# GpSimd copies half of the duplicated rows between its block sends, and a tile's places ahead of each tile store

**Profile.** How to read it: one execution, slowest core, us unless ns; L and a number is a source line. 1 busy time by engine, 2 the same in 40 slices (tenths; PEclk the granted TensorE clock), 3 DMA queues, 4 the chain that set the end, 5 groups by cost and what they waited for, 6 DMA issues and landing times.

```text
span 409.2 us, 10395 instructions
## 1 busy us (share of the span) xinstructions
PE 354.0 (86%) x2765; PEld 270.0 (66%) x2765; DVE 269.1 (66%) x1133; ACT 244.2 (60%) x743; POOL 190.7 (47%) x273
## 2 busy tenths in 40 slices
PE   4999989899999955899999996499987779999960
PEld 4676756577777634889999995155573557777740
DVE  4566878788888884676565556568558436555662
ACT  2599989699999943556565563358765124444420
POOL 5422245244453346544545555216737506666660
PEclk9999999899999985999999999589999999999995
DMA  7605999799999025667866672421101122232255
GB/s 154 103 16 194 386 275 237 173 221 223 212 199 206 16 67 141 174 161 193 220 165 194 170 192 90 130 75 36 58 27 54 44 50 76 80 83 79 85 172 155
DMA packets 61073, 57.16 MB, mean 140 GB/s; under 512 B 6042, under 2 KB 49703, under 8 KB 60768
## 3 DMA queue, kind: packets, MB, share of 16 engines
q1 hardware_dynamic: 56288, 48.10, 46.6%
q0 software_dynamic: 4736, 8.47, 6.4%
HBM read 36.12 MB, written 21.73 MB: 141 GB/s over the span
## 4 chain that ended last, share of the span: by engine, by line
PE 53%; DVE 12%; issue 11%; DMA 10%; ACT 5%; POOL 4%; SPq 3%; POOLq 1%; DVEq 0%; ACTq 0%
PE bank L767 7%; PE bank L896 6%; PE bank L778 6%; PE bank L901 6%; PE bank L792 4%; POOL layer_outputs L744 3%; DMA xfT<-in_xfT_dram 3%; PE bank L1103 3%; PE bank L1023 3%; DMA layer_outputs<-w_all 2%; DVE mx L1411 2%; DMA qexp<-layer_outputs 2%; PE bank L821 1%; SPq L548 1%; PE bank L979 1%
## 5 line engine op out<-in xcount | busy, mean ns | idle before, releaser
L1215 ACT ACTIVATE hT<-bank,w 128x128 f32<-128x128 f32 x176 | 50.8, 368 | 40.3 <-PE bank L896 39.3
L1151 ACT ACTIVATE ps<-bank,ntop 128x128 f32<-128x128 f32 x256 | 71.6, 385 | 3.1 <-DVE ntop L1412 3.0
L744 POOL DMA_INDIRECT layer_outputs<-w_all x40 | 39.7, 992 | 36.2 <-issue 19.3
L1411 DVE TENSOR_REDUCE mx<-bank 128x4 f32<-128x512 f32 x64 | 43.9, 685 | 16.4 <-PE bank L767 16.1
L896 PE MATMUL bank<-xT,w 128*128 128x128 f32 x352 | 48.9, 283 | 2.8 <-issue 1.5
L896 PEld LDWEIGHTS bank<-xT,w 128*128 128x128 f32 x352 | 44.2, 197 | 4.6 <-issue 4.5
L1160 ACT ACTIVATE pT<-bank 128x512 f32<-128x512 f32 x64 | 39.4, 616 | 8.6 <-PE bank L778 8.6
L778 PE MATMUL bank<-ident,ps 128*128 128x128 f32 x256 | 42.1, 288 | 1.2 <-ACT ps L1151 1.1
L732 POOL DMA_INDIRECT layer_rows<-rows_all,places x32 | 30.8, 964 | 24.0 <-DVE rows_all L1789 10.0
L767 PE MATMUL bank<-qexp 64*128 64x256 f32 x256 | 38.4, 421 | 0.1
L778 PEld LDWEIGHTS bank<-ident,ps 128*128 128x128 f32 x256 | 28.2, 143 | 15.1 <-ACT ps L1151 7.5
(11 more groups left out here) (329 smaller groups left out, 806.7 us busy)
## 6 DMA issues: line engine op xcount, KB each, us to landing
w<-in_L_ffn_w_dram SPq DMA_DIRECT2D x44, 258.0 KB, 2.9
layer_rows<-fill SPq DMA_DIRECT2D x10, 910.0 KB
w_all<-in_L_ffn_w_dram SPq DMA_DIRECT2D x24, 256.0 KB, 5.3
qexp<-layer_outputs SPq DMA_DIRECT2D x8, 512.0 KB, 4.1
xt<-layer_rows SPq DMA_DIRECT2D x45, 65.0 KB
w_all<-layer_rows SPq DMA_DIRECT2D x40, 65.0 KB, 1.9
xfT<-in_xfT_dram SPq DMA_DIRECT2D x16, 128.0 KB
layer_rows<-fill SPq DMA_DIRECT2D x1, 1560.0 KB, 11.1
```

Of the source, the lines that this page charges most:

```text
L744: g.indirect_dma_start(ys1_dram, bass.IndirectOffsetOnAxis(ap=xt1[r][:, P:P + 1].bitcast(U32), axis=0), yb1[r][:, :], None, bounds_check=Y ...
L1151: m = s.activation(ps[g % 2][:, t, :], psA[g][:, t * P:(t + 1) * P], ACT.Exp, bias=ntop[:, h:h + 1])
L1215: s.activation(hT[r % 2][:, c, :], banks[c][:, 0:P], ACT.Gelu, bias=w1[r][:, F0 + c:F0 + c + 1]).then_inc(gelu_done, 1)
L1411: cm.link(v.tensor_reduce(ofg(mx), view, AX_X, ALU.max, negate=True))
```

**Starting point.**

| what | value |
|---|---|
| median of 3 runs | 412.17 us (411.99 to 414.49) |
| profiled execution, own time | 411.02 us |
| span of the profile | 409.2 us |
| granted TensorE clock, mean | 0.95 |
| busy PE / DVE / ACT / POOL | 354.0 / 269.1 / 244.2 / 190.7 us |
| block sends, L732 | 32, 30.8 us busy, 964 ns each; issue to landing 2.3 us |
| tile stores, L744 | 40, 39.7 us busy, 992 ns each; issue to landing 2.3 us |
| tile loads, L576, issue to landing | 1.9 us |
| writes of `rows_all` by ScalarE, L1261 | 8, 593 ns median |
| multiply by GpSimd, 128x256, L668 | 611 ns |

**Computes.**

```python
# L1_cond_ref: pooled = masked softmax over one score per token, times hidden, / count
# L1_ffn_ref, 8 experts, 2 picks, F = 176
logits = x @ gate_w.T
topk_w, topk_i = top_k(softmax(logits), 2)
topk_w = topk_w / (topk_w.sum(-1) + 1e-20) * 2.5
g = silu(einsum('td,edf->etf', x, w_gate)) * einsum('td,edf->etf', x, w_up)
y = einsum('te,etd->td', combine(topk_w, topk_i), einsum('etf,efd->etd', g, w_down))
out = y + swiglu_shared(x)
```

**Change tried.** ScalarE writes only the first slot of `rows_all` (one activation a block instead of two). GpSimd fills the second slot: in front of each of a batch's two sends it copies half of the batch's 128 features (128 partitions x 64), and it waits for both halves in front of the second send. In the tile loop GpSimd copies the tile's places, 128x1, into a small buffer of their own, and waits for that copy in front of the store, which now reads its places there. Ahead of the copy it waits for the tile's load and for the store that last used the buffer.

```diff
+        places_of1 = [sb(f"places_of1_{r}", [P, 1], U32) for r in range(RING1)]
+        places_copied = sem("places_copied")
+        row_doubled = sem("row_doubled")
                 for t in range(BLK):
                     b = BLK * k + t
                     for s in range(2):
+                        half = slice(s * (P // 2), (s + 1) * (P // 2))
+                        g.tensor_copy(rows[1][:, b, half], rows[0][:, b, half]).then_inc(row_doubled, 1)
+                        if s == 1:
+                            pool.wait_ge(row_doubled, 2 * (b + 1))
                         g.indirect_dma_start(xs1_dram, bass.IndirectOffsetOnAxis(ap=places1[:, b, s:s + 1], axis=0),
                                              rows[s][:, b, :], None).then_inc(rows_sent, 16)
...
             for j in range(TILES1):
                 r = j % RING1
+                pool.wait_ge(xt1_in[r], 16 * (j // RING1 + 1))
+                atleast(pool, y1_sent[r], 16 * (j // RING1))
+                g.tensor_copy(places_of1[r][:, :], xt1[r][:, P:P + 1].bitcast(U32)).then_inc(places_copied, 1)
                 pool.wait_ge(yb1_ready, j + 1)
-                pool.wait_ge(xt1_in[r], 16 * (j // RING1 + 1))
-                g.indirect_dma_start(ys1_dram, bass.IndirectOffsetOnAxis(ap=xt1[r][:, P:P + 1].bitcast(U32), axis=0),
+                pool.wait_ge(places_copied, j + 1)
+                g.indirect_dma_start(ys1_dram, bass.IndirectOffsetOnAxis(ap=places_of1[r][:, 0:1], axis=0),
                                      yb1[r][:, :], None, bounds_check=YS1, oob_is_err=False).then_inc(y1_sent[r], 16)
...
             def keep_rows(k):
                 act.wait_ge(ro_in_ps, k + 1)
-                for r in rows:
-                    m = s.activation(r[:, BLK * k:BLK * (k + 1), 0:P], ps_rows[k % 2][:, :].rearrange("p (b d) -> p b d", b=BLK), ACT.Identity)
-                m.then_inc(ro_ready, 1)
+                s.activation(rows[0][:, BLK * k:BLK * (k + 1), 0:P], ps_rows[k % 2][:, :].rearrange("p (b d) -> p b d", b=BLK), ACT.Identity).then_inc(ro_ready, 1)
```

**Estimate beforehand.** The prediction took the block sends to bound the tile loop's start and GpSimd, at 2.02 us a store, to pace the loop: 412.2 + 5 (later start) + 16.5 (loop), near 433.5 us, range 424 to 440 us.

**After the run.** Run time went up by 5.0%.

| | before | changed |
|---|---|---|
| median, 10 runs each | 412.19 us | 433.27 us (431.25 to 436.07) |
| ratio to before, 95% interval | | 1.0501 [1.0467, 1.0535] |
| profiled execution: own time / span | 411.02 / 409.2 us | 435.09 / 433.3 us |
| first tile store starts | 336.34 us | 341.58 us |
| last tile store starts | 398.60 us | 422.95 us |

The kernel is 5.0% slower, 21.1 us by the medians. The two profiled executions lie 24.1 us apart; their own times happen to lie on the outer sides of the two medians.

The account below looks back on a forecast made before the run.

Parts of the forecast that it names:

- this sum: Tile loop: store 0.98, copy 0.19, gap 0.85, in all 2.02 us a store on GpSimd; 16.5 us more over the loop.
- strongest counter-argument: Tile loop and sends: store prepared while the copy runs, copies vanish, dropped ScalarE writes bring blocks forward; 411.5 us, not slower.
- The term that was mis-sized: the sends: Block sends: a pair takes near 3.3 us instead of 2.52 us; 6.3 us over eight pairs, about 0.8 us for two blocks.
- The 0.54 us: Block sends: gap of 0.54 us in place of 0.30 us where a send waits for a copy.
- the range's high end: Upper end of the range, 440 us: adds slower matmuls after the longer idle time.

**Why the prediction was right, and where its sizes were off.**

The prediction was 433.5 us, with a range of 424 to 440 us; measured were 433.27 us, 1.0501 [1.0467, 1.0535] times the time before.

**The main cause: GpSimd became the pacer of the tile loop.** With a copy of the tile's places, and a wait for it, ahead of every store, one turn of GpSimd takes 0.98 us of store, 0.19 us of copy and a gap of 0.83 us; 2.01 us, where TensorE needs 1.52 us a tile. The prediction took exactly this sum (2.02 us) from the first layer's loop, which has the same shape, and forecast 16.5 us. With only the tile loop's part of the change the kernel took 1.0409 [1.0306, 1.0512] times the time before, which is 16.9 us (20.6 us by the medians). In the two profiled executions the loop grew by 19.1 us, 2.6 us more than forecast: 78.4 us in 39 spacings of 2.01 us, and 3.0 us in four longer ones and some hundredths, which the sum had no term for.

**Why the gap is 0.83 us.** The prediction gave it as a measured size and no cause. The runs show it: the wait for the copy is a separate instruction, and GpSimd's sequencer takes up the store only behind it, 0.50 us, plus 0.19 us to the start, 0.07 us for the bounds check's register move, and 0.07 us in steps of 0.02 us. With the places copied one tile ahead the kernel took 415.74 us; with the move out of the loop 430.37 us; with that and the copy's wait carried by the store instruction 417.17 us. Same copies and same stores each time. The first of the three shows that what costs is the wait for the copy just ahead, the last that it costs by the instruction that waits.

**The prediction's strongest counter-argument was half true.** It said that a store would be made ready while the copy runs, so that both copies vanish. That does happen where the copy starts straight behind another store or send: in the block sends the gap behind a copy is 0.28 us or 0.16 us, and with the wait moved onto the store it is 0.28 us in the tile loop too. It does not happen in the change as written, where a wait instruction stands between copy and store. The Trainium skill, Perfetto Trace Analysis, section DMA Instruction — SWDGE (GPSIMD), has the sequencer decode such an instruction and push it to a queue, where it waits for its semaphores; its section Identifying Dependency Chains says that "instructions waiting on multiple engines may have EventSemaphore instructions inserted prior to the instruction". The traces agree with both: a gap of 0.28 us where the store itself waits for the copy, 0.76 us where an inserted instruction does.

**The term that was mis-sized: the sends.** The prediction made a pair of block sends 3.3 us instead of 2.52 us, by two copies of 0.3 us in full and 0.54 us behind the waited one. With 6.3 us for the last eight pairs and 0.8 us for the first two blocks, less 1.5 us for which the first tile had lain ready and 0.6 us of ScalarE, the tile loop would start 5 us later. A pair took 2.86 us: copies of 0.25 us, gaps of 0.16 and 0.28 us. From the first send to the last it took 47.47 us instead of 44.49 us, so the sends grew by 3.0 us and not by 7.1 us: 2.7 us in the last eight pairs, 0.3 us ahead of them, where GpSimd's idle time was not used up (2.36 us of it was left). From the first send to TensorE's first tile it took 51.16 us before the change, 52.83 us after it, 52.51 us with only the sends' part and 51.16 us with only the tile loop's part. So the sends moved the start of the tile loop by 1.3 to 1.7 us.

The 0.54 us was read from a send of the first layer behind a copy. Four rows of the kernel before show that the same send also has the short gap (start, duration, engine, line, work, [idle before <-releaser]):

```profile
156.31 0.20 POOL L677 CAST slots<-slotf 128x2 uint32<-128x2 f32 x1
156.78 0.98 POOL L683 DMA_INDIRECT layer_rows<-rows_all,slots  x1 [0.28 <-POOL slots L677]
...
159.26 0.19 POOL L677 CAST slots<-slotf 128x2 uint32<-128x2 f32 x1 [0.23 <-DVE slotf L1530]
159.99 0.96 POOL L683 DMA_INDIRECT layer_rows<-rows_all,slots  x1 [0.54 <-POOL slots L677]
```

Where the copy starts straight behind the send ahead, the gap is 0.28 us (0.39 us for the one other such copy there); where the copy itself had to wait for VectorE, it is 0.54 us. From the copy's start to the send's it is then 0.73 us, near the 0.50 and 0.19 us of the sequencer: it seems that the sequencer takes up the send only when the copy has been released, which no run tests by itself. The changed kernel's first send of the third block agrees, 0.68 us behind the start of a copy that had waited for VectorE. All other copies of the last two blocks start straight behind a send, so 0.28 us was the gap to take for a send that waits for one.

**Why the loop began near 5 us later all the same, and the sum came out so close.** In the profiled execution the first store came 5.2 us later. 1.4 us of this was there at the first block send (279.81 for 278.43 us), and 1.0 us of that lies ahead of every changed instruction; with only the sends' part the first send came at 277.67 us, 0.8 us earlier than before the change. The sends' part gave 1.7 us. The rest came after TensorE's first tile: from there to the first store it took 8.9 us instead of 6.75 us. The windows of the two kernels over that stretch (from:to, length, busy time of PE, PEld, DVE, ACT and POOL, granted clock, DMA share, GB/s), before and then after the change:

```profile
329.60:336.30 6.70, 5.21 (x26) 3.41 (x27) 2.63 (x10) 2.08 (x7) 0.00 (x0) 1.00 0.22 50
```

```profile
332.60:341.60 9.00, 7.72 (x26) 4.61 (x27) 2.60 (x10) 2.13 (x7) 0.16 (x2) 0.63 0.20 47
```

The granted clock was 0.63 instead of 1.00, the same 26 matmuls took 7.72 us instead of 5.21 us, and that is the other 2.2 us. The prediction had slower matmuls only in the range's high end. How much of this the change causes is open: with only the tile loop's part, where TensorE began at 330.02 us as before, the clock of that stretch was 0.62 too, and with only the sends' part 0.79. So the mechanism of the loop was right and its size near, but that 433.5 us lies within 0.3 us of the median is in part luck: the sends were taken more than 3 us too high, the loop 2.6 us too low, and 2.2 us of clock was left out.

**What to carry to other kernels.**

An engine off the critical path with 0.54 us of idle time a turn looks as if it had room for a 0.19 us copy; what has to fit is the copy and the time to make ready whatever waits for it. Look for the same instruction pair elsewhere in the trace and take its whole period, but compare what comes ahead of the pair too: the same send stood 0.28 us behind a copy that followed straight on a send, and 0.54 us behind a copy that had waited. If a dependent copy must go ahead of a store, do it one tile ahead (415.74 us in place of 433.27 us here), or let the store itself carry the wait for the youngest producer (417.17 us, with the bounds check's limit in a register).

**What the runs showed of the hardware that was not expected.**

- GpSimd's sequencer spends 0.50 us on an indirect store; behind a separate wait it is exposed, behind a wait that the store carries it is not, when the copy follows straight on another store: gaps of 0.76 us and 0.28 us behind the same 0.19 us copy. When the copy had to wait itself, the gap is 0.54 us in the first layer's sends.
- The register move of a bounds check costs 0.07 us when it is exposed (0.83 us to 0.76 us), not the 0.3 us that the gaps of 0.54 and 0.85 us in the first layer had suggested.
- A 128x64 copy by GpSimd takes 0.25 us and a 128x1 copy 0.19 us: 64 times the elements for 0.06 us more.
- The granted clock of the first tiles was 1.00 in the kernel before and 0.63, 0.62, 0.79, 0.63, 0.77 and 0.50 in the profiled executions of the six others, with the first store 6.75 us and 8.9, 8.9, 8.1, 8.9, 7.5 and 9.8 us behind TensorE's first tile: up to 3 us that comes or stays away.
